# Attention with a gated expert layer on eight cores: a gap between the base tiles of two heads, the causal mask on TensorE in the last head, and that head's pieces spread evenly

### What is the reference?

```python
xn = layernorm(x)
q, k, v = xn @ Wq.T + bq, xn @ Wk.T + bk, xn @ Wv.T + bv
s = softmax(where(causal, (q @ k.T) / sqrt(32), -inf)) @ v          # per head
base = xn @ base_W.T                                                 # (4, 2048, 4096)
probs = softmax(xn @ router_W.T);  w = top-2 of 8, normalised
inc = (xn @ lora_A[e]) * w[e] @ lora_B[e], summed over the 8 experts
g = silu(base + inc * 2)
out = x + s * g
```

### What does the change do?

When the builder would begin the first base tile of a head, it now refuses as long as its clock stands less than 16 us after the end of the last base tile of the head before. The limit of how many pieces of the next head's K, V and Q may be placed ahead rises from 46 to 64 of its 64, while the pace is still computed with 46. In the last head the pieces had twice the weight in the first 16 of the 32 steps; now they have the same weight in all. There also the mask is no longer added by VectorE: TensorE adds it into the scores in PSUM by one more product, of the identity with the mask (128x128), behind the scores of the row's last part. The vector clock of the builder drops its 0.4 us for the mask there.

```diff
+RELOAD = 16.0
-LAST_WEIGHT = [2.0] * 16 + [1.0] * 16
+LAST_WEIGHT = [1.0] * 32
+PE_MASK = NSTEP - 32
...
+    base_end = [0.0]
...
             gate[f] = vector
+            base_end[0] = clock
...
-        vector = max(vector, clock + 0.25) + 0.22 + (k1 - k0) * 0.00104 + 0.4 * (h == len(halves) - 1) + 0.2 * h
+        vector = max(vector, clock + 0.25) + 0.22 + (k1 - k0) * 0.00104 + 0.2 * h + 0.4 * (h == len(halves) - 1 and s < PE_MASK)
...
         if tile[0] == "F":
             f = base_no(*tile[1:])
+            if f % 16 == 0 and k == 0 and f > 0 and clock < base_end[0] + RELOAD:
+                return False
             return f < G or stored.get(f - G, 1e9) <= clock + 1.5
...
-        limit = min(64 * (min(s, NSTEP - 1) // 32) + 46, len(kvq))
+        limit = min(64 * (min(s, NSTEP - 1) // 32) + 64, len(kvq))
...
                     slot = scores(n)
+                    mask = s >= PE_MASK and k1 == halves_of(s)[-1][2]
                     for k in range(k0, k1, 512):
                         e = min(k1, k + 512)
                         m = nc.tensor.matmul(slot[:, k - k0:e - k0], qT[j][:, 128 * qb:128 * qb + 128],
-                                             kT[i % 2][:, k:e], start=True, stop=True)
+                                             kT[i % 2][:, k:e], start=True, stop=not (mask and e == k1))
+                    if mask:
+                        m = nc.tensor.matmul(slot[:, k1 - k0 - 128:k1 - k0], idb[:, :], maskn[:, :], start=False, stop=True)
...
-                    if h == both:
+                    if h == both and s < PE_MASK:
                         diag = scores(n)[:, k1 - k0 - 128:k1 - k0]
```

### What did one profiled run look like?

How to read it: one execution, slowest core, us unless ns; L and a number is a source line. 1 busy time by engine, 2 the same in 40 slices (tenths; PEclk the granted TensorE clock), 3 DMA queues, 4 the chain that set the end, 5 groups by cost and what they waited for, 6 DMA issues and landing times.

```text
span 1758.3 us, 35497 instructions; the slowest of 8 cores (1736.3 to 1758.3 us)
## 1 busy us (share of the span) xinstructions
PE 1664.3 (95%) x11565; PEld 1023.0 (58%) x11752; DVE 744.1 (42%) x1703; ACT 553.2 (31%) x1072; POOL 259.6 (15%) x339
## 2 busy tenths in 40 slices
PE   4799999988999999999999999999999999999995
PEld 1333466665666566656666466665666566665664
DVE  0468744552433343333343334333434343333555
ACT  2355123332232332333232323232323222322333
POOL 2001101120111211120111211111111211111001
PEclk9899999998999999999999999999999999999998
DMA  9994525866765956696766956678655956569546
GB/s 147 171 174 63 61 45 94 119 97 99 109 90 90 137 83 99 95 110 94 118 84 85 137 88 97 94 101 118 97 87 90 138 81 109 86 95 124 89 90 114
DMA packets 443391, 180.25 MB, mean 103 GB/s; under 512 B 316368, under 2 KB 440400, under 8 KB 440656
## 3 DMA queue, kind: packets, MB, share of 16 engines
q0 software_dynamic: 115824, 85.55, 37.6%
q1 hardware_dynamic: 327392, 92.42, 32.3%
HBM read 154.35 MB, written 16.78 MB: 97 GB/s over the span
## 4 chain that ended last, share of the span: by engine, by line
PE 82%; DMA 10%; issue 3%; DVE 2%; ACT 1%; SPq 1%; POOL 0%; another core or an unknown queue 0%; DVEq 0%; ACTq 0%; POOLq 0%
PE pj L560 41%; PE pj L572 24%; PE Ob L737 6%; DMA pp<-pp 6%; PE S L725 5%; DMA ws<-w 2%; PE S L637 2%; PE S L560 2%; DMA ws<-wf 1%; DMA out<-gt 1%; PE Ob L560 1%; SPq L1112 1%; ACT pp L1009 1%; PE pj L578 1%; DVE negm L888 1%
## 5 line engine op out<-in xcount | busy, mean ns | idle before, releaser
L560 PE MATMUL pj<-xn,ws 128*128 128x512 bf16 x3753 | 869.4, 380 | 34.9 <-DMA ws<-w 28.7
L560 PEld LDWEIGHTS pj<-xn,ws 128*128 128x128 bf16 x3872 | 371.6, 98 | 446.9 <-issue 43.0
L1009 ACT ACTIVATE pp<-S,negm 128x1024 bf16<-128x1024 f32 (+2 forms) x378 | 323.6, 859 | 703.6 <-DVE negm L892 377.4
L572 PE MATMUL pj<-ws,xn 128*128 128x256 bf16 x4096 | 482.9, 274 | 12.0 <-DMA ws<-wf 10.8
L572 PEld LDWEIGHTS pj<-ws,xn 128*128 128x128 bf16 x4096 | 398.7, 98 | 78.7 <-issue 14.1
L888 DVE TENSOR_REDUCE negm<-S 128x1 f32<-128x1024 f32 (+2 forms) x378 | 342.6, 908 | 171.7 <-PE S L725 143.9
L1077 POOL DMA_DIRECT2D gt<-xsel x128 | 110.6, 864 | 879.7 <-DVE gt L916 753.5
L916 DVE SCALAR_TENSOR_TENSOR gt<-Ob,rcp,gt 128x128 f32<-128x128 f32 x256 | 89.8, 351 | 270.6 <-PE Ob L737 237.0
L737 PE MATMUL Ob<-vt,pp 128*128 128x128 bf16 x2176 | 166.0, 221 | 26.4 <-DMA pp<-pp 19.4
L737 PEld LDWEIGHTS Ob<-vt,pp 128*128 128x128 bf16 x2176 | 142.2, 98 | 72.3 <-issue 38.7
L898 DVE SCALAR_TENSOR_TENSOR gt<-gt,pj 128x256 f32<-128x256 f32 x128 | 53.9, 421 | 291.5 <-ACT gt L1019 291.2
(11 more groups left out here) (113 smaller groups left out, 470.8 us busy)
## 6 DMA issues: line engine op xcount, KB each, us to landing
ws<-wkqv POOLq DMA_DIRECT2D x112, 256.0 KB, 5.0
xn<-xb POOLq DMA_DIRECT2D x16, 1024.0 KB, 77.3
ws<-wf POOLq DMA_DIRECT2D x64, 256.0 KB, 9.4
gt<-xsel POOLq DMA_DIRECT2D x128, 128.0 KB, 4.4
out<-gt SPq DMA_DIRECT2D x128, 128.0 KB, 2.3
pp<-pp SPq DMA_TRANSPOSE x384, 3.7
ws<-w POOLq DMA_DIRECT2D x4, 1024.0 KB, 35.1
kT<-wkqv POOLq DMA_DIRECT2D x1, 512.0 KB, 123.4
```

The lines of the kernel that those rows point to most:

```text
L560: m = nc.tensor.matmul(dst[:, :], w[:, 128 * ch:128 * ch + 128], xn[:, ts, ch, :], start=(k == 0 and no == 0), stop=(k == 3 and no == 7))
L572: m = nc.tensor.matmul(dst, xn[:, tb // 4, ch, 128 * (tb % 4):128 * (tb % 4) + 128], wfs[:, 256 * ch:256 * ch + 256], start=(ch == 0), sto ...
L1009: nc.scalar.activation(probs(n, k0, k1), scores(n)[:, 0:k1 - k0], AF.Exp, bias=negm[:, top:top + 1], scale=1.0, accum_out=rsum[:, c + h:c ...
```

### How fast was the old version?

| | |
|---|---|
| Median of 3 runs | 1751.46 us (1749.41 to 1758.97) |
| Profiled execution | 1759.86 us |
| Its span on the slowest core (core 2) | 1758.3 us; the other cores 1736.3 to 1750.5 us |
| TensorE (PE) busy | 1664.3 us, 95% |
| VectorE (DVE) busy | 744.1 us, 42% |
| ScalarE (ACT) busy | 553.2 us, 31% |
| TensorE waits for base weights (line 572), core 2 | 10.8 us in 2 waits |
| The same on cores 0, 3 and 4 | 11.6, 8.8 and 11.7 us in 2 waits |
| Granted TensorE clock from 390 to 410 us | 0.72 |
| TensorE busy in the last 19 us (from 1740) | 3.97 us |

### What happened to the run time?

Change in run time: -1.1%.

| | before | after |
|---|---|---|
| Median of 7 runs | 1752.55 us | 1734.63 us |
| Profiled execution | 1759.86 us | 1734.36 us |
| Its span, slowest core | 1758.3 us (core 2) | 1732.8 us (core 6) |
| Span, mean of the 8 cores | 1746.4 us | 1726.4 us |

The ratio is 0.9888, with a 95% interval of 0.9863 to 0.9913: the change makes the kernel 17.9 us faster by the medians, 19.6 us by the ratio.

A forecast was written before the change was run, and what follows sets the result against it. TensorE was taken to bound the kernel, so gains must come from its idle gaps. Terms: 12.5 (passage) + 5 (even weights) + 1 - 3 (mask), some 15 us, giving 1736 us, range 1728 to 1748.

The forecast's parts named there:

- The passage's size, 12 to 13 us: Passage from head 0 to head 1: of 14 us in two weight waits and slow products, 12 to 13 us come back.
- kept back 1 to 2 us: Passage from head 0 to head 1: 12 to 13 us expected back out of the 14 us counted there.
- That only this passage has the wait: Passages between heads: TensorE waits for base weights, 5.66 and 5.11 us, from head 0 to head 1; later passages show none.
- the new waits that the prediction feared at the six other passages: Rival: starved first half of last head, plus transpose or weight waits of 4 us per passage; about 1762 us; slower, chance 0.06.
- That distance and reach together fill the wait: Head 0 to head 1: 16 us of distance, with next head's projections free to fill it, returns 12 to 13 us.
- Even weights move about eight pieces from the first to the second half of the last head. I expect 5 us back there.: Last head, 1650 to 1740 us: moved pieces fill part of 10.4 us of TensorE idle time, returning 5 us.
- are a chain of waits that more filler cannot shorten: Kernel's last 19 us: filler gains nothing; only the mask's 295 ns comes off a few times, about 1 us.
- The mask: 1 us gained and 3 us paid: Last head: mask leaving VectorE gains about 1 us; its 32 TensorE products cost 2.1, perhaps 3 us with weights.
- a few times: Last 19 us: how often the mask's 295 ns was expected to come off the chain, about 1 us.

### Why was the prediction right in its sum and wrong in a part?

The main cause of the measured gain of 17.9 us is the passage from head 0 to head 1. TensorE stood there for 10.8 us until the base weights of head 1 had landed, and its products ran at a granted clock of 0.80 over the 35 us around. The change lets the list place eight pieces of projections in that time instead of two. With this part of the change alone, and the last head left as it was, the kernel took 1738.65 us against 1754.32, and the stretch that holds the passage was 13.5 us shorter in the mean of the cores. The last head gives the rest: changed alone, it made the stretch from the last load of base weights to the end 5.1 us shorter, and the kernel took 1745.29 us.

- **The passage's size, 12 to 13 us.** Right, at 13.2 us. The prediction took two waits and the slow products behind them, 14 us in all, from one timeline, and kept back 1 to 2 us. In the mean of the cores TensorE's waits from 380 to 420 us fell from 12.9 to 3.2 us; the other 3.5 us are, by difference, the products that no longer run at the lower clock. What was kept back is seen: TensorE now waits 2.7 us for ScalarE there, against 2.0 before. ScalarE in turn waits 5.99 us on core 2 for a transpose that takes 10.54 us while the weights are loaded; ahead of the passage the median is 3.5 us. The Trainium skill, in "DMA: Bandwidth & Descriptors", section "SWDGE vs HWDGE vs iDMA", says that transfers issued by GpSimd and those issued by SyncE, transposes among them, run on the same DMA engines. The trace is in line with it: from 385 to 410 us, beside the loads, the transposes' median from issue to landing was 7.2 us, and 11.0 before the change, two to over three times that of the stretch ahead (3.5 and 3.2); no run took the loads away to show that they are the cause.
- **That only this passage has the wait.** Right: the waits for base weights were 10.8 us on core 2 in the whole kernel before, and all of them lie here. The six later stretches between heads took 1012.4 us before and after, and the list of items there is the same, so the new waits that the prediction feared at the six other passages did not come.
- **That distance and reach together fill the wait.** Right, and neither does it alone. With the distance alone (the 16 us before a head's first base tile) the stretch that holds the passage was 8.2 us shorter, with the reach alone (64 pieces ahead instead of 46) 9.2, with both 13.5. The reach puts four pieces of projections into the load's time instead of two, the distance six, both eight.
- **"Even weights move about eight pieces from the first to the second half of the last head. I expect 5 us back there."** This step failed, and already at its premise. In the lists the second half of the last head holds 15 pieces before and 16 with even weights alone; the others stand in the first half under either setting, since its steps need them. What the weights changed is the order in the second half: the scores of steps 19 to 22 came to stand in a row with no piece between, where TensorE waited 3.37 us for ScalarE. With even weights alone the stretch from the last load of base weights to the end took 176.8 us instead of 168.0. Only with the builder's 0.4 us for the mask dropped as well did the list become a good one, and then, with the mask still on VectorE, that stretch took 166.4 us.
- **That the last 19 us "are a chain of waits that more filler cannot shorten".** Wrong. From the start of the product that closes the last base tile to the end it was 23.5 us before, 16.2 with even weights alone, and 12.2 with the whole change, where the last scores stand before the last piece and their exponentials and transposes run beside it. On the same core the time from the last load of base weights to that product grew by 5.4 us; so in the mean of the cores only 5.3 us were gained from that load to the end.
- **The mask: 1 us gained and 3 us paid.** Wrong in sign. With the list kept the same, moving the mask to TensorE made the same stretch 3.0 us shorter in the list of even weights alone (176.8 to 173.8) and 3.5 us in that of both changes of the last head (166.4 to 162.9). The cost was over-estimated: one product starts at 1716.76 us and the next at 1716.82, so 32 of them take about 1.9 us. The Trainium skill, in "TensorE: Matmul & The Clock Gate", section "Wait — 56ns, not 53.3ns?", states 55.6 ns from start to start for 128 columns at 2.4 GHz, which would be 1.8 us for 32, as an estimate. The trace agrees, with 0.06 us from start to start. The gain was under-estimated: 295 ns are taken out ahead of every step's maximum, not "a few times" at the end, and under the same list TensorE's waits for transposes in the last head fell from 3.7 to 2.1 us in the mean of the cores.

So 1736 us was near 1734.63 because the passage, the large term, was read from its own lines. For the last head it was luck: forecast were 5 us for even weights and a net loss of 2 for the mask, 3 in all. Measured were a loss of 8.8 us for even weights alone, a gain of 1.7 for the mask moved together with the builder's 0.4 us, and 5.1 for both together. The two do not add, since each makes another list, and nothing in the prediction spoke of that.

What stays open: which feature of the list of even weights costs its 8.8 us. The scores without a piece between them were read from its trace as a wait of 3.37 us, not tried alone. What the last scores ahead of the last piece are worth was not tried alone either.

### What carries over to other kernels?

When one buffer of weights is loaded again between two blocks of work, count how many microseconds of other work the list really holds between its last reader and the first user, and allow the scheduler to reach far enough ahead to fill them; either alone gave two thirds here. At the end of a kernel, look whether the last long chain stands before or behind the last piece of filler; in the best list here it stood before. A change of a weight or of a cost in a list scheduler is a new list: count the pieces in it and judge the list, not the intent of the parameter.

### What did the runs show of the hardware that was not expected?

While 2 MB of weights (8 loads of 256 KB) were loaded, DMA transposes of the same core took longer, and enough to matter: a transpose of probabilities took 10.54 us from issue to landing where the median ahead of the loads was 3.5 us, and ScalarE stood for 5.99 us behind it, as it had for 6.0 us before the change. And adding a 128x128 mask by a product with the identity, into the scores that lie in PSUM, holds TensorE's next product up by 0.06 us, against 0.295 us of VectorE's addition on the chain that it replaces.
